# A source table of 936 tiles instead of 960, and thirteen prelude copies moved from VectorE to ScalarE

**Profile.** The page is one execution under the profiler, slowest core; times in us unless marked ns, Lnnn a source line. Parts: engine busy times, 40 slices in busy tenths (PEclk is TensorE's granted clock), DMA queues, the critical chain, the costliest instruction groups (busy, mean ns, idle before and its releaser), DMA issues. The chain is left out here.

```text
span 5915.5 us, 120628 instructions
## 1 busy us (share of the span) xinstructions
PE 4499.4 (76%) x30315; PEld 3539.3 (60%) x30477; DVE 3426.0 (58%) x12716; ACT 2770.8 (47%) x5761; POOL 2977.9 (50%) x3092
## 2 busy tenths in 40 slices
PE   0124777777753877777738999999999599999997
PEld 0113777777752877777735555444444477777776
DVE  8613555565566776666677777200000578877777
ACT  4012444444431544444436666100000388888887
POOL 1776777777744777777710000000000177777775
PEclk9967999999986999999979999899999799999998
DMA  1011222222232222222202333555655255555554
GB/s 37 14 32 35 54 54 54 54 54 54 54 32 55 53 54 54 54 54 54 54 11 94 144 138 143 194 189 191 210 190 199 89 148 148 149 148 147 147 147 129
DMA packets 313905, 579.21 MB, mean 98 GB/s; under 512 B 73024, under 2 KB 218385, under 8 KB 313521
## 3 DMA queue, kind: packets, MB, share of 16 engines
q1 hardware_dynamic: 203328, 333.09, 17.0%
q0 software_dynamic: 110192, 242.20, 17.0%
HBM read 473.50 MB, written 102.37 MB: 97 GB/s over the span
## 5 line engine op out<-in xcount | busy, mean ns | idle before, releaser
L1436 POOL DMA_INDIRECT rings<-tab,stage_idx x2720 | 2650.6, 974 | 848.3 <-issue 814.7
L2027 PE MATMUL bs_a<-rings,slab_ab 128*128 128x512 bf16 (+1 forms) x3728 | 1071.2, 370 | 16.6 <-DMA rings<-adjacency 10.5
L1741 ACT ACTIVATE slab_ab<-a_x 128x512 f32<-128x512 f32 x460 | 274.7, 597 | 1444.7 <-PE a_x L1709 1369.6
L1421 POOL COPY stage_idx<-dst_idx 128x40 int32 (+1 forms) x44 | 16.0, 363 | 1713.8 <-POOLq L2143 1696.4
L1648 DVE SCALAR_TENSOR_TENSOR slab_acc<-slab_acc,slab_ab,a_o 128x129 f32 x1840 | 638.5, 347 | 397.5 <-PE a_o L1727 318.9
L1707 PE MATMUL a_x<-quarter,rings 128*128 128x128 f32 x3680 | 853.4, 315 | 0.0
L1706 PE MATMUL a_x<-far_bf,slab_ab 128*128 128x128 bf16 x1840 | 415.1, 226 | 523.7 <-issue 291.5
L1709 PE MATMUL a_x<-own,quarter 128*128 x3680 | 750.7, 288 | 0.0
L2027 PE MATMUL bs_a<-rings,slab_h 128*128 128x512 bf16 (+1 forms) x1844 | 678.9, 370 | 8.0 <-DMA rings<-adjacency 7.0
L1707 PEld LDWEIGHTS a_x<-quarter,rings 128*128 128x128 f32 x3680 | 590.2, 202 | 24.9
L1709 PEld LDWEIGHTS a_x<-own,quarter 128*128 128x128 f32 x3680 | 593.6, 203 | 0.0
(11 more groups left out here) (418 smaller groups left out, 7442.5 us busy)
## 6 DMA issues: line engine op xcount, KB each, us to landing
rings<-adjacency SPq DMA_DIRECT2D x182, 896.0 KB
adjacency<-rings SPq DMA_DIRECT2D x91, 896.0 KB, 3.5
rings<-in_edge_t SPq DMA_DIRECT2D x880, 64.0 KB
rings<-tab,stage_idx POOLq DMA_INDIRECT x2720
tab<-rings SPq DMA_DIRECT2D x52, 131.0 KB
tab<-rings SPq DMA_DIRECT2D x26, 256.0 KB, 2.1
grouped<-slab_acc POOLq DMA_INDIRECT x245
out<-slab_x SPq DMA_DIRECT2D x1, 3072.0 KB
```

Of the source, the lines that this page charges most:

```text
L1436: pool.indirect_dma_start(out=place[:, slot, k, :], out_offset=None, in_=table, in_offset=bass.IndirectOffsetOnAxis(ap=stage_idx[:, half * ...
L2027: last = pe.matmul(ap[q % 2][:, 0:w], part[:, i * P:(i + 1) * P], counts[:, 0:w], start=(i == 0 and k == 0), stop=(i == BLKS - 1 and k == 2))
```

**Starting point.**

- median of 3: 5918.02 us (5917.47 to 5924.4)
- profiled execution: 5918.14 us, span 5915.5 us
- mean granted TensorE clock: 0.927
- busy: PE 4499.4 us (76%), DVE 3426.0 (58%), ACT 2770.8 (47%), POOL 2977.9 (50%)
- first edge pass: begins at about 509 us of the span, its last merge is at 1743 us
- prelude of the second pass: its copies begin at 1854.4 us, VectorE clears the sums at 1907.1 us

**Task.**

```python
src = jnp.concatenate([_s, _d, _loop])      # random ends and self loops
dst = jnp.concatenate([_d, _s, _loop])
_o = jnp.argsort(dst, stable=True)          # the edges come sorted by dst
...
h = jnp.maximum(_layernorm(x, axis=-1), 0.0)
x = x + _L0_gnn_ref(h, edge_index, L0_gnn_W, L0_gnn_a)
...
def _L0_gnn_ref(x, edge_index, W, a):
    h = x @ W.T
    e = s_src[src] + s_dst[dst]
    e = jnp.where(e > 0, e, NEG_SLOPE * e)
    row_max = jnp.maximum(jax.ops.segment_max(e, src, num_segments=N), 0.0)
    v = jnp.exp(e - row_max[src])
    row_sum = jax.ops.segment_sum(v, src, num_segments=N)
    v = v / row_sum[src]
    return jax.ops.segment_sum(v[:, None] * h[dst], src, num_segments=N)
```

**Change tried.**

`TILES0` goes from 960 to 936, so the first pass runs over 234 batches instead of 240. As 234 isn't a multiple of the rings of ten and twenty, `steps` and `feed` now run the batches behind the last full round straight. In the prelude of the second pass the copies of the 13 groups go from VectorE to ScalarE; VectorE's copies of the three near windows stay. The stage that projects both ends for the last edge pass (`both_ends`) is the same before and after.

```diff
-TILES0 = 960
+TILES0 = 936
...
-assert P * COLS + (GROUP - 1) * P * BLKS + BLKS * P <= MOST0 * P and BATCHES0 % (ARING * TURNS) == 0
+assert P * COLS + (GROUP - 1) * P * BLKS + BLKS * P <= MOST0 * P
...
-    for s in range(count, count + lag):
+    for s in range(max(head, count // ring) * ring, count + lag):
         peeled(s)
...
+            count = order["count"]
+            pairs_of_turns, rest = divmod(count, ARING * TURNS)
+
+            def fetch(half, turn, n=ARING):
+                pool.tensor_copy(stage_idx[:, half * ARING:half * ARING + n, :].rearrange("p r k -> p (r k)"),
+                                 idx[:, bass.ds(turn * (ARING * U), n * U)]).then_inc(staged, 1)
+
+            def turns(first, opening, n_of=(ARING,) * TURNS, n_next=ARING):
+
                 for half in range(TURNS):
                     turn = first + half
-                    pool.wait_ge(staged, turn + 1)
-                    for r in range(ARING):
+                    after = (*n_of[1:], n_next)[half]
+                    if n_of[half]:
+                        pool.wait_ge(staged, turn + 1)
+                    for r in range(n_of[half]):
...
-                        if r == ARING - 1 and not (closing and half == TURNS - 1):
-                            fetch(1 - half, turn + 1)
+                        if r == ARING - 1 and after:
+                            fetch(1 - half, turn + 1, after)
...
-            turns((pairs_of_turns - 1) * TURNS, False, True)
+            turns((pairs_of_turns - 1) * TURNS, False, n_next=min(rest, ARING))
+            if rest:
+                turns(pairs_of_turns * TURNS, False, (min(rest, ARING), max(0, rest - ARING)), 0)
...
                         if n:
-                            dve.wait_ge(self.turned, taken[0])
+                            dve.wait_ge(self.turned, groups_done)
+                        groups_done += len(self.groups(c, width))
...
-                        for g in self.groups(c, width):
-                            bank = banks[g % 2][:].rearrange("p k e -> p (k e)").rearrange("p (e s) -> p e s", s=64)
-                            out = pair_numbers(g).rearrange("p i e -> p e i")
-                            if g < GRPS - 1:
-                                take(out, bank[:, :, 0:BLKS])
-                            else:
-                                take(out[:, 0:8:4, :], bank[:, 0:8:4, 0:BLKS])
...
+            def on_scalar(self, act, banks):
+                with act.If(is_in_order(act) == 1):
+                    act.wait_ge(self.chain, 1)
+                    for g in range(GRPS):
+                        bank = banks[g % 2][:].rearrange("p k e -> p (k e)").rearrange("p (e s) -> p e s", s=64)
+                        out = pair_numbers(g).rearrange("p i e -> p e i")
+                        each = slice(0, 8, 1 if g < GRPS - 1 else 4)
+                        act.wait_ge(self.turned, g + 1)
+                        act.activation(out[:, each, :], bank[:, each, 0:BLKS], ACT.Copy).then_inc(self.taken, 1)
...
                 @block.scalar
                 def _(act):
+                    if prelude:
+                        prelude.on_scalar(act, xp)
+
```

More of the change, by code:

```diff
@@ L1440, in turns @@
                             ).then_inc(got[slot], 16)
-            pairs_of_turns = order["count"] // (ARING * TURNS)
             fetch(0, 0)
-            turns(0, True, False)
+            turns(0, True)
             with pool.Fori(1, pairs_of_turns - 1) as i:
-                turns(i * TURNS, False, False)
-            turns((pairs_of_turns - 1) * TURNS, False, True)
+                turns(i * TURNS, False)
+            turns((pairs_of_turns - 1) * TURNS, False, n_next=min(rest, ARING))
+            if rest:
+                turns(pairs_of_turns * TURNS, False, (min(rest, ARING), max(0, rest - ARING)), 0)
         def arrived(eng, got, s, r, per):
@@ L1478, in on_vector @@
                 count = [0]
-                taken = [0]
+                groups_done = 0
                 def link(ins):
@@ L1484, in link @@
                     dve.wait_ge(self.chain, count[0])
-                def take(out, turned):
-                    taken[0] += 1
-                    dve.wait_ge(self.turned, taken[0])
-                    dve.tensor_copy(out, turned).then_inc(self.taken, 1)
                 with dve.If(is_in_order(dve) == 1):
```

**Estimate beforehand.** The whole kernel was taken to wait for the ends of two stages, the first edge pass and the next pass's prelude: 5918 - 37 - 6 = 5875 us, range 5863 to 5888 us.

**Effect.** Run time went down by 0.85%.

| | before | after |
|---|---|---|
| median | 5918.83 us | 5868.86 us (5865.45 to 5874.18) |
| ratio of the times | | 0.9915, 95% interval 0.9897 to 0.9932 |
| profiled execution, span | 5915.5 us | 5863.6 us |
| mean granted TensorE clock | 0.927 | 0.934 |

The medians fell by 50 us. The profile splits that by the starts of three instructions of VectorE, first in the kernel before and then after: the clearing of the sums (once in each edge pass) and the first instruction of the prelude, from the view of one source line (duration ns min/median/max, first and last start in us).

What follows compares the result with a forecast made beforehand.

Steps and rivals of the forecast that it cites:

- Six batches at 5.0 us each are 30 us: First edge pass: at ScalarE's pace of 199 batches in 1000 us, dropping six batches saves 30 us.
- The batches taken away were the slow ones, as all their slots fetch row 0: End of first edge pass: eight batches past the last filled tile fetch row 0, 6.7 us each; six go.
- 37 us for the pass: First edge pass: ScalarE, waiting for DMA until about 1733 us, is through at about 1696 us, 37 us less.
- 928 filled tiles, so that 936 suffice: First edge pass's table: 928 tiles estimated filled from the sizes, so 936 are enough.
- fallback: If filled tiles exceed 936: three gather passes replace the adjacency stages, about 7500 us; given 2%.
- 6 us for the prelude: Next edge pass's prelude: VectorE waits about 6.9 us a piece instead of 10.1 us; with allowance, 6 us saved.
- an allowance for slower copies on ScalarE: Prelude: strided copies on ScalarE may be slower, so the saving was counted as 6 us.
- The copies' own duration: Prelude copies: 1.95 us mean on VectorE; ScalarE takes 0.6 us for 128x512, with slower strided copies allowed for.
- Straight-line code for the last batches: End of first edge pass: running the last batches as straight-line code could cost 2 or 3 us.

**Why the prediction was right.**

The forecast was 5875 us and the change gave 5868.86 us. The main cause of the outcome is the shorter first edge pass: with its table cut to 936 tiles and nothing else changed, the kernel took 5879.26 us against 5919.43 us, 40 of the 50 us. The copies on ScalarE are worth another 6 us in their stage.

- **Six batches at 5.0 us each are 30 us: right.** The pace is 199 batches in 1000 us before and after. With different rows in the empty tiles, 248 batches instead of 240 kept it too, with a DMA share of 0.2.
- **The batches taken away were the slow ones, as all their slots fetch row 0: right, and it is what carries the forecast past 30 us.** With different rows for the 32 empty tiles of the kernel before and nothing else changed, it took 15.3 us less and the DMA share of 0.9 was gone. With 14 more empty batches than the changed kernel it took 94.4 us more, 6.7 us each, which is the price that was read from 0.27 MB at 40 GB/s. A single other row, 3000, brought the high share back.
- **37 us for the pass: right within what the runs resolve, and 40 us is as good.** The forecast read ScalarE's last batch from windows of 10 us, at 1733 us and, with 234 batches, at 1696 us; it started at 1730.9 and 1690.9 us. Six batches at the 6.7 us of their gathers would have given 40 us, and the pace with the measured surplus of 1.7 to 1.9 us a batch 40 to 41 us. The profiles don't decide between them: up to the last batch the pass got 39 us shorter in the profiles before and after, but 36 us with the table alone (its last batch at 1695.1 us, the pass from 509.4 us). Two executions with the same number of batches differed by 3 to 4 us there.
- **928 filled tiles, so that 936 suffice: right.** Sorting the input edges as the kernel does gives exactly 928. The eight slow batches in the trace of the kernel before (52 us at 6.7 us each) already said so. No fallback was taken, so its price of some 1600 us stays an estimate.
- **6 us for the prelude: right, 6.3 us, but the size is in part luck.** The forecast was that copies on ScalarE hide behind arithmetic only in part, as VectorE must wait for the transposes of a piece before it overwrites their source. That is what the traces show. Its working was 10.1 us of waiting and copying a piece before, and 6.9 us of waiting after, so 3.2 us a piece or some 10 us for three; it went down to 6 us by an allowance for slower copies on ScalarE. The allowance was needed for another reason: four copies on VectorE overlap and take 7.11 us together, not 4 x 2.1 us, so a piece cost 8.0 us before. After, VectorE waits 6.2 us. (The arithmetic of a full piece took 8.9 us and not the 7.9 us of the forecast, which drops out of the difference.)
- **The copies' own duration: not as one row suggested, and foreseen only as an allowance.** ScalarE passes 128x512 in 597 ns in the Relu of the first pass, but these copies of 128x392 take 2242 ns at the median, against 2112 ns on VectorE, and four of them together 7.14 us against 7.11 us. The move to another engine didn't make them faster; all of the gain is overlap.
- **Straight-line code for the last batches: no cost seen.** With 248 batches and different rows in the empty tiles, the last eight are gathered by straight-line code, and two batches still go by in every 10 us.

What stays open: the stages behind the prelude took 3.4 us less after the change, but in the profiles with one part of the change each they took 4010.4 and 4016.2 us, against 4008.4 before and 4005.0 after, so no cause need be sought in the change. Which part of the path of a fetch is slow when all fetches go to one row wasn't tried; the runs show only that it is the row and not its number or the place in the pass. Nor was it tried how many equal rows it takes. About one slot in ten of the filled tiles is empty too (928 x 128 slots for 106,250 edges) and fetches row 0, and the DMA share there is 0.23, against 0.20 to 0.23 where the empty tiles fetch different rows: scattered repeats cost little.

**What to carry to other kernels.**

Padding isn't free and not even as cheap as real work: an empty gather whose slots all name one row can be the slowest of the stage, so look at the DMA share of the last batches by themselves, and give padding slots rows that differ where they can't be cut. Here that alone, with the number of tiles left at 960, was worth 15.3 us. When moving work to another engine, ask what the first engine must still wait for: here 22 us of copies left VectorE and 6 us came off the stage.

**What the runs showed of the hardware.**

- An indirect gather of 128 rows of 524 bytes moves eight rows in a packet. Such a packet takes about 0.26 us of a DMA engine when the rows differ and 1.47 us when all are the same row, an estimate from the DMA views that takes the tiny packets as free. With row 3000 the DMA share rises as with row 0. The gathers' rate falls from 54 to 40 GB/s although the engines are then busy for 0.9 of the time instead of 0.2.
- The 128x392 copy from PSUM in f32 to SBUF in bf16, whose innermost elements lie 16 bytes apart in the output, takes 2.1 to 2.2 us on VectorE and on ScalarE alike, and four in a row take 7.1 us: 4.5 ns an element (7.11 / 1568). The Trainium skill (SBUF — State Buffer, Door 1: The DMA port swizzle) says that SBUF is reached in lines of 16 bytes and that each access which crosses to a new line pays. The near-equal durations on the two engines agree with that, and so does ScalarE's Relu of 128x512, which writes its elements side by side and takes 597 ns, 1.2 ns an element; no run here changed the stride, so it isn't shown.
